# Attention probabilities of the last stage: split in SBUF and transposed by DMA instead of by TensorE through PSUM

## The diff under test

The probabilities of block p stay in SBUF: ScalarE writes their high half and VectorE their low half in a new tile `phl`, in row order, and SyncE then issues two DMA transposes (one for each half) into `prT`, the operand of PV. TensorE's four transposes of `ex` and their PSUM bank go away. PV waits for both transposes to land instead of for the low half.

```diff
+        phl = cb_("phl", [P, 2, 2, HEADS * KEYS], F16)
...
 (SyncE)
+                if real(p):
+                    q = (k - PV_AT) % 2
+                    sp.wait_ge(pt_lo, p + 1)
+                    sp.sem_inc(pt_go, 1)
+                    for t in range(2):
+                        sp.dma_start(prT[:, q, t, :, :], phl[:, q, t, :], transpose=True).then_inc(pt_landed[q], 16)
                 if real(y):
                     sp.wait_ge(yb_done, y + 1)
...
 (TensorE)
-                if real(p):
-                    if isinstance(b, int) and p == 0:
-                        pe.wait_ge(p_evac, ALL_JOBS)
-                    pe.wait_ge(pr_done, p + 1)
-                    at_least(pe, pt_lo, p)
-                    transpose4(PT_B, ex[:, (k - PV_AT) % 4, :, :].rearrange("p h n -> p (h n)"), pt_tr)
...
-                    pe.wait_ge(pt_lo, p + 1)
+                    if isinstance(b, int) and p == 0:
+                        pe.wait_ge(p_evac, ALL_JOBS)
+                    pe.wait_ge(pt_landed[(k - PV_AT) % 2], 32 * ((BSUBS // 2) * b + (k - PV_AT) // 2 + 1))
                     at_least(pe, x2_done, p)
                     product3(pe, PV_B[:, :], pairs(prT[:, (k - PV_AT) % 2], batch_of(vw_w, pb_), PAIRS))\
...
 (ScalarE)
-                    hi_part(p, pt_tr, prT[:, (k - PV_AT) % 2, 0], PT_B, pt_hi, PROB_SCALE)
+                    act.wait_ge(pr_done, p + 1)
+                    at_least(act, pv_done, p - 1)
+                    act.activation(phl[:, (k - PV_AT) % 2, 0, :], probs(k), ACT.Copy, scale=PROB_SCALE)\
+                       .then_inc(pt_hi, 1)
...
-                    at_least(act, pt_tr, s - 3)
+                    at_least(act, pt_lo, s - 3)
...
 (VectorE)
-                    lo_part(p, pt_hi, prT[:, (k - PV_AT) % 2], PT_B, pt_lo, PROB_SCALE)
+                    dve.wait_ge(pt_hi, p + 1)
+                    dve.scalar_tensor_tensor(phl[:, (k - PV_AT) % 2, 1, :], probs(k), PROB_SCALE,
+                                             phl[:, (k - PV_AT) % 2, 0, :], ALU.mult, ALU.subtract).then_inc(pt_lo, 1)
```

More of the change, by code:

```diff
@@ L1143, in bass_decoder_kernel @@
         kv, kept, gk, gf = cb_("kv", [P, E]), cb_("kept", [P, 1]), cb_("gk", [P, 1]), cb_("gf", [P, 1])
-        T2_B, S_B, PT_B, PV_B, T3_B = bank[0:5]
+        T2_B, S_B, PV_B, T3_B = bank[0], bank[1], bank[3], bank[4]
         WE_BANK = (bank[5], bank[7])
@@ L1160, in bass_decoder_kernel @@
         t2_tr, t2_hi, t2_lo = sem("t2_tr"), sem("t2_hi"), sem("t2_lo")
-        pt_tr, pt_hi, pt_lo = sem("pt_tr"), sem("pt_hi"), sem("pt_lo")
+        pt_hi, pt_lo, pt_go = sem("pt_hi"), sem("pt_lo"), sem("pt_go")
+        pt_landed = [sem(f"pt_landed{n}") for n in range(2)]
         t3_tr, t3_hi, t3_lo = sem("t3_tr"), sem("t3_hi"), sem("t3_lo")
@@ L1188, in fresh, with probs @@
             return not isinstance(j, int) or AHEAD <= j < NSUB
+        def probs(k):
+            return ex[:, (k - PV_AT) % 4, :, :].rearrange("p h n -> p (h n)")
         def a_over(eng):
@@ L1211, in step @@
             def step(b, k, j):
-                y = j(Y_AT)
+                p, y = j(PV_AT), j(Y_AT)
+                if real(p):
[4 more added lines that the diff above has]
+                        sp.dma_start(prT[:, q, t, :, :], phl[:, q, t, :], transpose=True).then_inc(pt_landed[q], 16)
                 if real(y):
```

## What the kernel has to compute

```python
x = x + _L0_attn_ref(_layernorm(x), ...)                 # stages before: projections, convolution, gate
x = x + _L0_xattn_ref(_layernorm(x), ctx, mask, ...)     # last stage, first half
x = x + _L0_ffn_ref(_layernorm(x), Wg, We, be)           # last stage, second half

def _L0_xattn_ref(inputs_q, inputs_kv, attention_mask, ...):
    scores = einsum('bhtd,bhTd->bhtT', q, k) * scale     # 8 heads, 64 keys
    probs = softmax(where(mask, scores, -1e30))
    summed = einsum('bhtT,bhTd->bhtd', probs, v)         # then @ Wo + bo
```

## Baseline

| what | value |
|---|---|
| median of three runs | 1352.76 us |
| profiled execution, own time | 1351.66 us |
| its span | 1349.9 us |
| busy over the span: PE, DVE, ACT, POOL | 96%, 61%, 42%, 35% |
| 1150 to 1200 us (last stage), busy of 50 us: PE, DVE, ACT, POOL | 49.38, 41.83, 32.41, 38.93 us |
| DMA share in those 50 us | 0.17 |
| granted TensorE clock in those 50 us | 1.00 |

### One profiled run, no edit

One profiled execution on the slowest core, in us unless ns is written; L12 is line 12 of the kernel. 1 busy time (PEld: TensorE's weight loads), 2 busy tenths in 40 slices (PEclk: granted clock), 3 DMA queues, 4 the chain that ended last, 5 costly groups with the idle time before them and its releaser, 6 DMA issues. The chain is left out here.

```text
span 1349.9 us, 20926 instructions
## 1 busy us (share of the span) xinstructions
PE 1295.7 (96%) x7180; PEld 683.0 (51%) x7180; DVE 824.5 (61%) x2017; ACT 568.8 (42%) x1408; POOL 474.7 (35%) x492
## 2 busy tenths in 40 slices
PE   4799999999999999999999999999996999999997
PEld 1355445545555544554554555455553555555553
DVE  4857428536634842743674375276666788888886
ACT  3644214314422421422442243144385666666662
POOL 0224203402410330340141043024105677777774
PEclk9899999999999999999999999999998999999999
DMA  8330010001001001000100100101110121111111
GB/s 293 132 110 1 1 63 1 1 32 32 1 1 63 1 1 64 1 0 1 63 1 0 63 1 0 63 0 64 32 63 9 33 62 49 58 51 55 54 40 40
DMA packets 23398, 54.00 MB, mean 40 GB/s; under 512 B 3344, under 2 KB 4112, under 8 KB 21392
## 3 DMA queue, kind: packets, MB, share of 16 engines
q1 hardware_dynamic: 23312, 52.87, 11.2%
HBM read 36.09 MB, written 16.78 MB: 39 GB/s over the span
## 5 line engine op out<-in xcount | busy, mean ns | idle before, releaser
L70 PE MATMUL bank<-xT,in_w 128*128 128x512 f16 x512 | 194.0, 379 | 1.7 <-DVE xT L208 1.7
L72 PE MATMUL bank<-xT,in_w 128*128 128x512 f16 x512 | 194.0, 379 | 0.0
L71 PE MATMUL bank<-xT,in_w 128*128 128x512 f16 x512 | 194.0, 379 | 0.0
L1082 POOL TENSOR_TENSOR hsum<-hh 128x512 f32<-128x512 f32 x8 | 10.2, 1274 | 412.3 <-DVE hh L956 412.3
L1082 POOL TENSOR_TENSOR hsum<-hsum,hh 128x512 f32<-128x512 f32 x48 | 61.1, 1274 | 174.5 <-DVE hh L956 174.5
L960 DVE SCALAR_TENSOR_TENSOR hT<-hh,hT 128x512 f16<-128x512 f32 x64 | 73.9, 1155 | 44.5 <-ACT hT L844 44.5
L844 ACT ACTIVATE hT<-hh 128x512 f16<-128x512 f32 x64 | 40.3, 630 | 139.2 <-DVE hh L956 139.2
L822 ACT ACTIVATE work<-bank 128x512 f16<-128x512 f32 x64 | 37.3, 583 | 142.0 <-PE bank L72 142.0
L70 PE MATMUL bank<-hT,conv_fc_w 128*128 128x512 f16 x256 | 97.0, 379 | 0.0
L71 PE MATMUL bank<-hT,conv_fc_w 128*128 128x512 f16 x256 | 97.0, 379 | 0.0
L72 PE MATMUL bank<-hT,conv_fc_w 128*128 128x512 f16 x256 | 97.0, 379 | 0.0
(11 more groups left out here) (255 smaller groups left out, 3222.5 us busy)
## 6 DMA issues: line engine op xcount, KB each, us to landing
xs<-in_x_dram SPq DMA_DIRECT2D x8, 1024.0 KB, 5.2
x_scratch<-xs SPq DMA_DIRECT2D x8, 1024.0 KB, 3.9
out_dram<-xs SPq DMA_DIRECT2D x32, 256.0 KB, 2.0
xs<-x_scratch SPq DMA_DIRECT2D x24, 256.0 KB, 3.0
stage<-in_in_wT_dram SPq DMA_DIRECT2D x3, 1024.0 KB, 13.8
stage<-in_fc_wT_dram SPq DMA_DIRECT2D x2, 1024.0 KB, 9.0
raw<-in_out_wT_dram SPq DMA_DIRECT2D x2, 1024.0 KB, 13.4
raw<-in_cproj_w_dram SPq DMA_DIRECT2D x1, 2048.0 KB, 18.5
```

The lines of the kernel that those rows point to most:

```text
L70: pe.matmul(out, l_hi, r_hi, start=start and n == 0, stop=False)
L71: pe.matmul(out, l_hi, r_lo, start=False, stop=False)
L72: mm = pe.matmul(out, l_lo, r_hi, start=False, stop=stop and n == last)
L1082: pool.tensor_tensor(hsum[:, :], first_h, hh[:, g % 2, :], ALU.add)\
```

## Expected

The prediction took the last stage's ring, about 7.6 us plus 4 us of transfers, to set an 11.6 us step: about 1.9 us more in each of 32 steps, about 61 us, plus a little contention, giving 1420 us (1372 to 1500).

## Measured

Change in run time: +8.3%.

| | before | after |
|---|---|---|
| median | 1352.62 us | 1464.97 us |
| runs | 4, 1352.2 to 1353.03 | 4, 1463.65 to 1465.65 |
| span of the profiled execution | 1349.9 us | 1463.3 us |
| PE busy | 1295.7 us (96%) | 1327.0 us (91%) |

The ratio is 1.0829, with a 95% interval of 1.0815 to 1.0842: 112 us slower.

A forecast was written before the change was run, and what follows sets the result against it.

The forecast's parts named there:

- the ring: Last stage: PV, its add, statistics, normalisation, high half, low half, then the next PV; claimed nearly as long as the step.
- What TensorE saves: Last stage: dropping four transposes of the probabilities saves about 0.6 us of each 9.72 us step, about 19 us over 32.
- The ring without the transfer: Last stage, add following PV at once: 2.75 + 3.54 + 1.30, about 7.6 us, leaving transfers about 2.1 us.
- The transfer: Between low half and PV: two DMA transposes issued in a row on one queue, 4 us estimated, 2.6 to 6.5 possible.
- The step becomes 7.6 + 4, or 11.6 us: Last stage: ring plus transfer make each step about 1.9 us longer, about 61 us over 32 steps.
- Contention: DMA transfers against the block loads: a little time added to the sum, no figure given.
- The other side: Last stage: pair lands within 2 us, PV isn't held, steps shorten up to 0.6 us, about 1336 us; faster: 0.08.

## Afterwards

### Why the prediction was right about the cause and short in the size

**The main cause.** The change put two DMA transposes, 3.87 us from the end of the split to the start of the value product, into the ring that sets the step of the last stage, where 1.00 us had stood before; and TensorE, idle for about 2.4 us in front of the product, then ran much of it at the lower of its two clock levels in 18 of 24 middle steps. The two parts were separated on the chip: with eleven matmuls that nothing uses put into TensorE's wait in each step, the kernel took 1429.41 us instead of 1464.97, so 35.6 us went with the clock. The other 76.8 us, up from the 1352.65 us of before, are mostly the transfer in the ring; they hold what the lower clock still cost at the ends, where the last two value products took 4.1 and 4.4 us even so, in place of 2.75 us. With the same transposes made one step earlier, off the ring, the kernel took 1336.16 us.

**What TensorE saves.** The prediction gave the removed transposes at most 0.6 us in each step, about 19 us in all. With the same transposes started one step earlier, off the ring, the step fell from 9.72 to 9.03 us and the kernel by 16.5 us: 0.69 us a step, a little above that bound, as TensorE was then busy all the time and before for 49.4 of 50 us. The term was about right, and the change as made could collect none of it.

**The ring without the transfer.** Predicted: 7.6 us, from the value product through the add, the statistics, the normalisation and the two splits. In one middle step after the change in which the clock stayed full, the step was 11.61 us and the stretch from the end of the split to the product 3.91 us, which leaves 7.7 us. Right.

**The transfer.** Predicted: 4 us for the pair. Measured: 3.87 us, of which 2.50 us are the two issues in a row. The size was right. With plain copies in their place the same stretch took 2.84 us, so even a transfer that turns nothing would have overrun the roughly 2 us that were free.

The Trainium skill, Advanced Engine Details and Errata, section X-Bar Transpose (TRN2), says that "TRN2 transpose DMAs are as fast as regular DMAs". At this size the trace differs: each 128x512 f16 transpose held SyncE for 1.26 us and landed 2.5 us after its issue, each plain copy of the same tile 0.56 and 2.1 us, and the measurement decides.

**Where the step failed.** "The step becomes 7.6 + 4, or 11.6 us": this holds in six of 24 middle steps (11.60 to 11.66 us), and in the others the step is 12.84 to 13.38 us. The sum took the value product at its old 2.75 us, as if TensorE's speed didn't depend on what the prediction itself announced, that it would stand idle. In the step read most closely it took 4.20 us from its start to the add: the granted clock was 1.00 for the first 1.05 us of it and 0.53 for the next 3.0 us. The 35.6 us that the kernel won when TensorE was kept busy in the wait would bring 1420 to within 10 us of the measured 1465 us.

The Trainium skill, TensorE: Matmul & The Clock Gate, section HAM oscillation — how this bites in real kernels, describes a kernel whose waits for DMA between groups of matmuls bring TensorE back to its half clock again and again. The trace agrees: 18 of those 24 steps were longer than the full-clock 11.6 us, and in the one looked at most closely the clock fell inside the product that followed the wait.

**Contention.** The little that was added for it, some 6 us, is borne out by no run: stores landed in 2.0 us before and after, loads in 3.0 and 3.1 us. What it stood in for lay elsewhere. The sum gave every one of the 32 steps the same 1.9 us, and the first and last blocks cost more: with the transfer in the ring and TensorE kept busy, the last two intervals between the adds of the value products were 13.76 and 13.26 us instead of 7.69 and 7.71.

**The other side.** The case for about 1336 us supposed a pair of transfers that lands within 2 us of the split. It takes 3.87 us; the time itself was reached (1336.16 us) in another way, by starting the same pair a step earlier.

### What to carry to other kernels

Before work is moved from a busy engine to DMA, find the ring that sets the step and see whether the transfer starts early enough to land outside it: here the same 64 transposes made the kernel 8.3% slower in the ring and 1.2% faster one step ahead of it. An engine that is busy 49.4 of 50 us can have a ring of waits close behind it (here 7.6 us without the transfer, in a step of 9.72), and taking 0.6 us of work from it is worth nothing once 3.87 us go into that ring. If the change makes TensorE wait, price the matmuls behind the wait at both clock levels.

### What was unexpected in the hardware

- With an idle time of about 2.4 us ahead of twelve matmuls, TensorE ran part of them at its lower clock level in 18 of 24 middle steps. In 17 of these the clock fell within the first 1.4 us of the product; in one the product began at the lower level and ended at the higher. In the other six steps, one of them with an idle time of 2.31 us, all twelve ran at the full clock, and so they did in the middle steps with plain copies in place of the transposes, with 1.28 to 1.42 us of idle time. What decides between two steps that look alike was not tested.
- Useless matmuls paid: eleven in each step, 2.4 us of work in the wait, made the kernel with the transposes in the ring 35.6 us faster.
- Issuing costs: a transpose of 128x512 f16 within SBUF held SyncE for 1.26 us (median of 64), a plain copy of it 0.56 us.
